# GNN kernel: between the SAGE layers and the convolution, q is made alone and p afterwards from kept transposed rows

## The edit

Transposed x1 of every chunk is kept, in the first half of `pq` (the second half holds `res`). The loop over the chunks makes only q. After it a second loop makes p, chunk 6 first and chunk 0 last; VectorE's bias adds move there too and write over the kept rows that are no longer needed. GpSimd clears `acc`, and the copy of x1 into `x_sb` is a transfer on the sync engine's queue, which also carries q. GpSimd no longer copies x1.

```diff
@@ -124,7 +124,11 @@
 
         work = sb("work", [P, 9728])
         hr = work[:, 0:896].rearrange("p (u f) -> p u f", f=F)
-        hT = work[:, 896:1792].rearrange("p (u f) -> p u f", f=F)
+
+        def x1T_of(it, w=0, n=CW):
+
+            return pq[:, bass.ds(it * (CW * F) + w * F, n * F)].rearrange("p (u f) -> p u f", f=F)
+
 
         def hr_of(it):
 
...
@@ -423,6 +427,10 @@
             store_parts(EA_TURNS - 1)
 
             with sp.Fori(0, NCH) as it:
+                sp.wait_ge(s["x1_ready"], it + 1)
+                sp.dma_start(chunk(x_sb, it, F), x1c).then_inc(s["x1_sent"], 16)
+                sp.wait_ge(s["x1_sent"], (it + 1) * 16)
+                sp.sem_inc(s["x_kept"], 1)
                 sp.wait_ge(s["q_staged"], (it + 1) * 4 + 2)
                 sp.dma_start(q_dram[bass.ds(it * (CW * P), CW * P), :].rearrange("(u p) f -> p u f", p=P),
                              q_staged(it % 2)).then_inc(s["q_written"], 16)
@@ -530,8 +538,9 @@
             sage_gathers(2)
 
             with pool.Fori(0, NCH) as it:
-                pool.wait_ge(s["x1_ready"], it + 1)
-                gp.tensor_copy(chunk(x_sb, it, F), x1c).then_inc(s["x_kept"], 1)
+                pool.wait_ge(s["var_z"], it + 1)
+                gp.tensor_copy(acc[:, bass.ds(it * (CW * FA), CW * FA)], zero[:, :].to_broadcast([P, CW * FA]))\
+                    .then_inc(s["acc_clear"], 1)
 
             pool.wait_ge(s["q_written"], NCH * 16)
             with pool.Fori(0, NG // GB) as m:
@@ -695,7 +704,7 @@
             sage_sums(2)
             pe.wait_ge(s["added_items"], 3 * NI + OHS)
 
-            with pe.Fori(0, NCH) as it:
+            for it in range(NCH):
                 pe.wait_ge(s["x1_ready"], it + 1)
                 pe.wait_ge(s["x1_copied"], it * 2 + 1)
                 for wins in QUADS:
@@ -706,13 +715,15 @@
                     pe.wait_ge(s["x1_copied"], it * 2 + b // 2 + 1 + 1)
                     pe.wait_ge(s["q_staged"], it * 4 + b + 1)
                     for u in wins:
-                        last = te.matmul(ps[:, 2 + b % 2, u % 2 * 2 * F:(u % 2 + 1) * 2 * F], lhsT=hT[:, u, :],
+                        last = te.matmul(ps[:, 2 + b % 2, u % 2 * 2 * F:(u % 2 + 1) * 2 * F], lhsT=x1T_of(it)[:, u, :],
                                          rhs=w1_sb[:, 2 * F:4 * F], start=True, stop=True)
                     last.then_inc(s["x1_q"], 1)
+
+            for n, c in enumerate(reversed(range(NCH))):
                 for b, wins in enumerate(PAIRS):
-                    pe.wait_ge(s["p_done"], it * 4 + b + 1)
+                    pe.wait_ge(s["p_done"], n * 4 + b + 1)
                     for u in wins:
-                        last = te.matmul(ps[:, P_BANKS[b], u % 2 * 2 * F:(u % 2 + 1) * 2 * F], lhsT=hT[:, u, :],
+                        last = te.matmul(ps[:, P_BANKS[b], u % 2 * 2 * F:(u % 2 + 1) * 2 * F], lhsT=x1T_of(c)[:, u, :],
                                          rhs=w1_sb[:, 0:2 * F], start=True, stop=True)
                     last.then_inc(s["x1_p"], 1)
 
@@ -940,10 +951,9 @@
 
             def copy_x1(it):
 
-                act.wait_ge(s["x1_p"], it * 4 + 1)
                 for k, wins in enumerate(QUADS):
                     act.wait_ge(s["x1_tr"], it * 2 + k + 1 + 1)
-                    sc.copy(hT[:, wins[0]:wins[-1] + 1, :], ps_tr[:, wins[0]:wins[-1] + 1, :]).then_inc(s["x1_copied"], 1)
+                    sc.copy(x1T_of(it, wins[0], len(wins)), ps_tr[:, wins[0]:wins[-1] + 1, :]).then_inc(s["x1_copied"], 1)
 
             def copy_q(it):
 
@@ -1412,22 +1422,20 @@
                 link(last)
                 alone(dve)
                 statistics("z", hr_of(it), st6, mv, ve)
-                if not isinstance(it, int) or it > 1:
-                    add_b1(it - 2)
-                v.tensor_copy(acc[:, bass.ds(it * (CW * FA), CW * FA)], zero[:, :].to_broadcast([P, CW * FA]))\
-                    .then_inc(s["acc_clear"], 1)
                 if not isinstance(it, int) or it > 0:
                     dve.wait_ge(s["x1_ready"], it)
                 coefficients("z", it, mv, ve, rs, nm)
                 assert chain[0] == per, chain[0]
 
-            def add_b1(it):
-
+            def add_b1(k, it):
+
+                if it == 0:
+                    dve.wait_ge(s["x1_p"], NCH * 4 + 1)
                 for b, wins in enumerate(PAIRS):
                     n = len(wins)
-                    dve.wait_ge(s["x1_p"], it * 4 + b + 1 + 1)
+                    dve.wait_ge(s["x1_p"], k * 4 + b + 1 + 1)
                     v.tensor_tensor(
-                        pq[:, bass.ds(it * (CW * 2 * F) + wins[0] * 2 * F, n * 2 * F)].rearrange("p (u f) -> p u f", u=n),
+                        pq[:, it * (CW * 2 * F) + wins[0] * 2 * F:it * (CW * 2 * F) + (wins[0] + n) * 2 * F].rearrange("p (u f) -> p u f", u=n),
                         ps[:, P_BANKS[b], 0:n * 2 * F].rearrange("p (u f) -> p u f", u=n),
                         b1_sb[:, :].unsqueeze(1).to_broadcast([P, n, 2 * F]), ALU.add).then_inc(s["p_done"], 1)
 
@@ -1436,8 +1444,8 @@
             new_x1(1)
             with dve.Fori(2, NCH) as it:
                 new_x1(it)
-            add_b1(NCH - 2)
-            add_b1(NCH - 1)
+            for k, c in enumerate(reversed(range(NCH))):
+                add_b1(k, c)
             n_links += per * NCH
             dve.wait_ge(s["acc_clear"], 3 * NCH + 1)
             dve.wait_ge(s["x_kept"], NCH + 1)
```

More of the change, by code:

```diff
@@ L257, in build_gnn @@
             idx_ready landed onehots added_items summed iota_put h_ready h_transposed h_copied res_ready res_kept
-            prod_act prod_dve var_z rs_z coef_z bl2_put xb_put xb_kept x1_ready x1_tr x1_copied x1_q x1_p p_done q_staged q_written x_kept acc_clear
+            prod_act prod_dve var_z rs_z coef_z bl2_put x1_sent xb_put xb_kept x1_ready x1_tr x1_copied x1_q x1_p p_done q_staged q_written x_kept acc_clear
             ea_in ea_put ea_1 ea_r1 ea_2 ea_r2 ea_3 ea_written ea_free we_split we_in
```

## What the kernel has to compute

```
edge_index = stack([src, dst])                      # N=6250 nodes, E=100000 edges, F=128
h = x                                               # three SAGE layers
for i in range(3):
    mean = segment_sum(h[src], dst) / clip(count(dst), 1)
    h = mean @ Wl[i] + bl[i] + h @ Wr[i]            # relu after the first two
x = layernorm(x + h)                                # this is x1 in the kernel
z = concat([x[dst], x[src], edge_attr])             # convolution
msg = sigmoid(z @ Wf.T + bf) * softplus(z @ Ws.T + bs)
agg = segment_sum(msg, dst)
h = relu(layernorm(batchnorm(agg) + x) * ln_gamma + ln_beta)
x = layernorm(x + h + x)
```

## The kernel as it stood

| what | value |
|---|---|
| three timed runs | 4371.17, 4369.25, 4328.78 us; median 4369.25 us |
| profiled execution | 4325.99 us, its span 4323.7 us |
| mean granted TensorE clock of the span | 0.683 of full speed |
| busy share: POOL, PE, DVE, ACT | 71%, 58%, 45%, 26% |
| stage between SAGE and convolution | from 3052.32 us (first L1409) to 3125.57 us (first L1487) |
| in one turn of it, DVE: bias adds of p (L1429), clear (L1417) | 2.22 us for four, 0.62 us |
| copy of x1 by POOL (L534) | 0.93 us, seven times |
| transfer of 896 KB of q (L427), of 448 KB of y: issue to landing | 4.1 us, 3.3 us |

### One profiled run, no edit

How to read it: one execution, slowest core, us unless ns; L and a number is a source line. 1 busy time by engine, 2 the same in 40 slices (tenths; PEclk the granted TensorE clock), 3 DMA queues, 4 the chain that set the end, 5 groups by cost and what they waited for, 6 DMA issues and landing times.

```text
span 4323.7 us, 57502 instructions
## 1 busy us (share of the span) xinstructions
PE 2493.0 (58%) x12182; PEld 2043.9 (47%) x12183; DVE 1955.5 (45%) x4020; ACT 1143.1 (26%) x2179; POOL 3063.7 (71%) x3220
## 2 busy tenths in 40 slices
PE   5444444556444445555544444455688888888874
PEld 4334444446334444445433444444555555555553
DVE  3122222224122222223433333322688888888887
ACT  1000000002000000000100000000488888888875
POOL 4777777776777777776677777777277777777760
PEclk7555555557555555555655555555799999999997
DMA  6222121122122221222433332221244444444431
GB/s 214 52 53 53 52 53 52 53 53 75 52 53 53 52 53 52 53 53 53 123 103 109 113 112 67 53 53 52 79 130 127 127 127 127 128 127 127 127 106 30
DMA packets 292207, 359.85 MB, mean 83 GB/s; under 512 B 174421, under 2 KB 222958, under 8 KB 291887
## 3 DMA queue, kind: packets, MB, share of 16 engines
q0 software_dynamic: 115728, 264.72, 22.7%
q1 hardware_dynamic: 175696, 94.04, 7.5%
q10 hardware_dynamic: 752, 0.74, 0.1%
HBM read 314.20 MB, written 52.19 MB: 85 GB/s over the span
## 4 chain that ended last, share of the span: by engine, by line
POOL 58%; issue 32%; DVE 3%; DMA 2%; PE 2%; ACT 1%; POOLq 1%; ACTq 0%; DVEq 0%; SPq 0%
POOL gath L523 43%; POOL gath L542 15%; DMA gath<-y_dram,idx 1%; ACT work L927 1%; DMA y_dram<-work 0%; PE ps L671 0%; POOLq L520 0%; ACTq L852 0%; PE ps L661 0%; DVE work L1334 0%; DMA acc<-in_xT 0%; PE ps L777 0%; POOLq L517 0%; PE ps L576 0%; PE ps L709 0%
## 5 line engine op out<-in xcount | busy, mean ns | idle before, releaser
L523 POOL DMA_INDIRECT gath<-y_dram,idx x2352 | 2219.1, 944 | 792.2 <-issue 723.4
L637 PE MATMUL ps<-gath,work 128*128 x5952 | 1407.9, 418 | 1520.1 <-ACTq L870 1397.0
L637 PEld LDWEIGHTS ps<-gath,work 128*128 128x128 f32 x5952 | 1247.7, 314 | 1680.2 <-issue 1680.2
L1278 DVE TENSOR_TENSOR acc<-acc,ps 128x129 f32 x744 | 215.6, 290 | 2098.2 <-PE ps L637 2057.2
L542 POOL DMA_INDIRECT gath<-q_dram,idx x832 | 818.7, 984 | 262.9 <-issue 252.8
L867 ACT COPY idx<-srcT_sb 128x4 int32 (+1 forms) x579 | 111.7, 193 | 2746.3 <-DMA gath<-y_dram,idx 2181.3
L1261 DVE SCALAR_TENSOR_TENSOR work<-ps,w_of,dstT_sb 128x512 f32<-128x512 f32 x753 | 559.9, 744 | 2.1 <-issue 2.1
L742 PE MATMUL ps<-pq,work 128*128 x1664 | 485.5, 394 | 95.6 <-DVE work L1472 64.9
L742 PEld LDWEIGHTS ps<-pq,work 128*128 128x128 f32 x1664 | 251.2, 191 | 208.6 <-issue 135.4
L1472 DVE TENSOR_TENSOR work<-ps,gath 128x1024 f32<-128x1024 f32 x208 | 253.9, 1221 | 70.3 <-issue 58.7
L1463 DVE TENSOR_TENSOR acc<-acc,ps 128x128 f32 x832 | 236.8, 285 | 92.6 <-PE ps L759 64.6
(11 more groups left out here) (215 smaller groups left out, 1306.4 us busy)
## 6 DMA issues: line engine op xcount, KB each, us to landing
gath<-y_dram,idx POOLq DMA_INDIRECT x2352, 2.5
ea_sb<-ea_parts SPq DMA_DIRECT2D x832, 32.0 KB
ea_parts<-pq SPq DMA_DIRECT2D x128, 196.0 KB, 2.6
gath<-q_dram,idx POOLq DMA_INDIRECT x832, 2.8
y_dram<-work SPq DMA_DIRECT2D x21, 448.0 KB, 3.3
eaT_sorted<-in_eaT SPq DMA_DIRECT2D x2, 3136.0 KB, 20.0
pq<-eaT_sorted SPq DMA_DIRECT2D x16, 392.0 KB
q_dram<-work SPq DMA_DIRECT2D x7, 896.0 KB, 4.1
```

What stands on the lines that cost most here:

```text
L523: pool.indirect_dma_start(msg[:, u, 0:F], None, y_dram, bass.IndirectOffsetOnAxis(ap=idx[:, u:u + 1], axis=0)).then_inc(s_quad[q], 16)
L637: last = te.matmul(ps[:, i % OHS, 0:FA], lhsT=oh4[:, i % OHS, u, :], rhs=gath[:, bass.ds(places[i] + u * FA, FA)], start=u == 0, stop=u == ...
```

## Expected

It took the convolution to be bound by gather issue on GpSimd (832 at 1.29 us). Turns +4.9 us and new wait +5.5 us, with something back from a warm clock, gave about +8 us: 4376 us, range 4330 to 4392 us.

## Timing with the edit

About level: a run takes 0.39% more time than it did.

The changed kernel takes 4352.46 us (median of 42 runs, 4349.39 to 4355.52); the kernel before, run beside it, 4328.59 us (median of 42 runs, 4322.89 to 4373.12). The ratio is 1.0039, with a 95% interval of 1.0027 to 1.0052: slower, by less than 1%. Seven of the 42 runs of before, two of the three behind the 4369 us shown ahead of the prediction among them, lie near 4370 us, about 42 us above the others, and none of the changed kernel does; this is why the medians are 24 us apart and the ratio gives 17 us, and why those seven are so was not looked into.

A forecast was written before the change was run, and what follows sets the result against it.

The forecast's parts named there:

- the two places where the loss would come: The stage's six turns, 4.9 us more, and GpSimd's new wait at the convolution's start, 5 to 6 us.
- a warm clock at the start of the convolution: At the convolution's start: something comes back from the warm clock, with the sum then about +8 us.
- The relief of VectorE: In the stage: bias adds (2.22 us) and clear (0.62 us) leave VectorE; six turns at best 2.6 us less.
- The transfer of x1: In the stage's turns: it queues behind that of q, 4.1 + 3.3 us, just inside the turn.
- The clock in the turns: In the stage: TensorE idles about 4 us per turn, transposes slow down; six turns take 58.8 us, 4.9 us more.
- The run-ahead of the gathers: At the convolution's start: GpSimd runs ahead while p takes 22.3 us, leaving 5 to 6 us of new wait.
- the fifth group's indices: At the convolution's start: they come some 32 us after last p began, wanted after about 27 us; 5 to 6 us wait.
- the slow case: In the convolution: engines left out of step, each of 208 groups 0.25 us longer, about 4425 us; chance 0.04.

The follow-up runs named there:

- the changed kernel with TensorE kept busy: Changed kernel with the 14 product records of p done once more in each turn into banks nobody reads; 4343.26 us, ratio 1.0032 to before.
- the kernel with the shorter product: Changed kernel with VectorE's last product of each convolution group made for two of its four tiles; 4393.34 us, ratio 1.0148.

## Afterwards

### Why the prediction was wrong

The prediction said: no change that counts, about 8 us more, 4376 us, range 4330 to 4392 us. Within 1% was right, and so were the two places where the loss would come. The size was not: 24 us by the medians, 26 us in the profiled executions. The level was off as well: the sum was added to 4369 us, the median of three runs, where 42 runs have 4328.59 us. From there it gives 4337 us, below the measured 4352 us. So that 4352 us lies in the range is owed to its width and to a level set too high, not to the sum. (The sum also took some 2.4 us off its 10.4 us for a warm clock at the start of the convolution, for which no row stood and which no run priced; and 4369 + 8 is 4377.)

**The main cause.** The kernel is slower because p was taken out of the turns. That costs 9.4 us in the stage, as TensorE idles 3.25 us per turn and its granted clock drops from 0.91 to 0.69, and 14.8 us at the start of the convolution, as TensorE and VectorE begin it that much later. Three short falls of TensorE's granted clock inside the convolution, 1.1 us each, are the rest. The kernel before with only 21.4 us of idle products put in front of its convolution took 4339.85 us against 4328.17 us: its first sum (VectorE's first addition of gathered rows) was 13.2 us later and its end 12.3 us. The changed kernel with p done a second time inside the turns, read by nobody, had its stage back at 72.7 us from 83.5 us. With p made for one chunk alone the first sum came 14.7 us earlier than in the changed kernel; the kernel took 4343.62 us, only 9 us less, because VectorE's pause per turn of the convolution's loop grew by 0.13 us, for a reason that is open.

**The relief of VectorE, rightly small.** Taking the bias adds and the clear off VectorE was to leave a turn of 8.3 us set by ScalarE and TensorE. With TensorE's clock held up by extra products, or with the clears and the transfer alone changed, the last four turns took 8.3 us each. The transfer of x1 was said to fit behind that of q, and did: with it and the clears alone the kernel took 4326.78 us, ratio 0.9997 (0.9987 to 1.0007).

**The clock in the turns: right mechanism, 4.9 us said, 9.4 us measured.** The prediction held it likelier that TensorE, idle in every turn once p is gone, falls to its lower clock. It took the first turn of the kernel before, 9.8 us, as the model of such a turn, and counted six of them. In that turn of before the clock had come back on the way: its q took 4.6 us. In the changed kernel, with nothing behind q, q takes 5.3 us and most turns 10.4 us: the six turns took 7.9 us more, and the last q, which the sum left out, 1.6 us more (5.0 us instead of 3.4 us). The Trainium skill has this in "TensorE: Matmul & The Clock Gate", section "Part 1: The HAM clock gate", which says that the lower clock is the default and that activity releases it. The traces agree: fewer busy microseconds of TensorE (43 instead of 54 in 72) at a lower granted clock, and both back with idle work added.

**The run-ahead of the gathers: the step that failed.** The prediction took the convolution to be bound by GpSimd's gathers, since they and their issue fill it (1.29 us times 832), and concluded that the other engines could start late as long as no gather had to wait: 5.5 us, for the fifth group's indices. Measured were 14.8 us. Two things were wrong in it. The wait was too small: GpSimd waited 6.67 us for the fourth group's indices, which the step left out, and 3.90 us for the fifth's, 10.6 us together. And the gathers were not what sets the pace. An engine that is never idle need not be: in its whole convolution the kernel before shows one wait for a gather, VectorE's, of 1.1 us, and from 3160 to 4200 us VectorE is the busier of the two:

```profile
3160.00:4200.00 1040.00, 852.93 (x4844) 601.91 (x4844) 896.88 (x1615) 847.30 (x1210) 792.70 (x806) 1.00 0.47 127
```

(busy time of TensorE, its weight loads, VectorE 896.88 us, ScalarE, GpSimd 792.70 us). Both repeat in 20.61 us per four groups. Where TensorE was made late by idle products alone, a group's last gather started 7.7 us before its sum instead of 3.3 us, so that no sum had to wait for it, and VectorE and TensorE still took 20.61 us: it is their own pace, with no slack in it. With VectorE's work per group made 0.27 us shorter, that distance fell back to 3.1 us within 20 groups. The first sum came 13.2 us late with the idle products, 14.8 us in the changed kernel and 18.7 us in the changed kernel with TensorE kept busy, and each time the lateness arrived at the end, to within 1 us. The changed kernel lost 3.2 us more on the way: three times TensorE's granted clock was 0.51 to 0.54 for 3.4 us, and VectorE waited for it for 1.1 us each time, where the kernel before has no such fall and no such wait. Why the clock fell there is open.

**Why GpSimd's pace equals VectorE's.** Sixteen gathers at 1.25 us are 20.0 us, less than the 20.61 us of the others. One in sixteen is held until 0.81 us after the end of VectorE's gates instruction (the longest one with both inputs in SBUF, 1.22 us per group), and loses the 0.6 us by which GpSimd had got ahead: in the kernel before all 49 gathers counted that start while this instruction is in progress end 0.81 us after it, in the kernel with the shorter product all 186. So GpSimd's time in the convolution is partly VectorE's, and the share that its gathers have in the chain of waits (15% of the span before) hides it. The Trainium skill, "SBUF — State Buffer", section "Who interferes with whom", says that a VectorE instruction with two SBUF inputs contends with a GpSimd instruction that reads SBUF. The traces agree for the gates instruction, whose two inputs are in SBUF, for the product of two SBUF inputs (three gathers of the changed kernel end 0.82 us after it), and for the addition from PSUM, which held up no gather. That this lock is the mechanism was read from the order of the rows; no run took the second SBUF input away.

**What the slow case was.** The prediction gave 0.04 to engines out of step, 0.25 us longer per group. The changed kernel kept its 20.61 us per four groups, so it did not come there. The kernel with the shorter product shows that such an order exists: almost every group has one long gather, and the 208 groups take 46 us more from the first sum to the last add than before, 0.22 us each.

**What stays open.** Why the granted clock fell in three turns of the convolution and not in the others. Nor was it tried how the change would do with p made first for the windows that the convolution needs first.

### What to carry to other kernels

Work that an engine does in the shadow of another's costs nothing there, and taking it out can cost twice, as here: the engine fell to its lower clock, and the work stood where it had no shadow. Before calling a stage bound by its busiest engine, look who waits for that engine; here nobody did, and a late start of the others went into the end one for one. Compare the periods of the engines over a whole turn of the loop, and take as slack only what is left between them.

### What the runs showed that was not expected

- Adding 14 records of unused products per turn made the changed kernel 9 us faster (4343.26 against 4352.46 us).
- f32 products of 8 columns took nearly as long as those of 256: with 8 columns in 84 of 98 records they took 20.8 us, with 256 in all 21.3 us, paced by the weight loads at 0.21 us each.
- In the middle of a dense convolution TensorE's granted clock was 0.51 to 0.54 for 3.4 us, three times, and each cost 1.1 us.
- Making VectorE's work in each group 0.27 us shorter (a product of 0.42 us instead of 0.69 us) made the kernel 41 us slower, because a gather of nearly every group then met VectorE's gates instruction and took 1.1 to 1.9 us instead of 0.95 us.
